# New step placement for every stage of the four rows, and another set of 42 GpSimd-driven scan steps

**Profiler page.** One profiled execution on the slowest core, in us unless ns is written; L12 is line 12 of the kernel. 1 busy time (PEld: TensorE's weight loads), 2 busy tenths in 40 slices (PEclk: granted clock), 3 DMA queues, 4 the chain that ended last, 5 costly groups with the idle time before them and its releaser, 6 DMA issues. The chain is left out here.

```text
span 571.3 us, 6141 instructions; the slowest of 8 cores (565.0 to 571.3 us)
## 1 busy us (share of the span) xinstructions
PE 453.3 (79%) x2136; PEld 315.6 (55%) x2136; DVE 489.3 (86%) x391; ACT 357.6 (63%) x507; POOL 414.8 (73%) x192
## 2 busy tenths in 40 slices
PE   5792765899899696677988895787899789785886
PEld 4261644577457584456535782564645567453774
DVE  3728768899978988989989899799998994999994
ACT  3576258677849816767859933665997852781620
POOL 1003877948697985895769976665989996989981
PEclk9876566788779797989979796798998989988899
DMA  6669500001367400100157700100049701000001
GB/s 168 200 169 306 189 0 7 31 1 37 89 225 229 120 20 18 37 1 1 38 184 231 247 20 18 37 2 0 1 83 328 251 20 56 1 0 1 0 1 37
DMA packets 17742, 48.64 MB, mean 85 GB/s; under 512 B 1776, under 2 KB 11440, under 8 KB 13744
## 3 DMA queue, kind: packets, MB, share of 16 engines
q1 hardware_dynamic: 17712, 48.26, 27.0%
HBM read 41.96 MB, written 6.29 MB: 84 GB/s over the span
## 5 line engine op out<-in xcount | busy, mean ns | idle before, releaser
L1010 POOL TENSOR_TENSOR h<-h,BC 128x1024 f32<-128x1024 f32 x127 | 297.9, 2361 | 49.0 <-DVE h L941 48.8
L941 DVE TENSOR_TENSOR_SCAN h<-decay,drive 128x1024 f32<-128x1024 f32 x88 | 200.3, 2276 | 4.6 <-ACT decay L780 2.5
L606 PE MATMUL yT<-eye,h 128*128 128x128 f32 x1024 | 149.3, 298 | 41.1 <-POOL h L1010 27.0
L606 PEld LDWEIGHTS yT<-eye,h 128*128 128x128 f32 x1024 | 131.2, 154 | 81.1 <-issue 41.4
L925 DVE TENSOR_TENSOR drive<-du_p,BC 128x1024 f32<-128x1024 f32 x88 | 108.2, 1230 | 19.4 <-DMA BC<-rows_out 11.4
L780 ACT ACTIVATE decay<-DELTA,negA 128x511 f32<-128x511 f32 x176 | 114.9, 710 | 0.1
L941 DVE TENSOR_TENSOR_SCAN h<-decay_p,h 128x1024 f32<-128x1024 f32 x40 | 91.2, 2279 | 6.8 <-POOL h L1025 3.4
L780 ACT ACTIVATE decay_p<-DELTA,negA 128x511 f32<-128x511 f32 x80 | 51.8, 680 | 31.3 <-DVE h L941 31.2
L495 PE MATMUL general<-XNT,W_g 128*128 128x512 f32 x96 | 57.2, 737 | 14.4 <-ACT HG L626 7.1
L633 ACT ACT_TABLE_LOAD x52 | 66.7, 1283 | 1.6 <-PEq L1095 0.7
L1025 POOL TENSOR_TENSOR h<-XC,BC 128x1024 f32<-128x1024 f32 x21 | 49.4, 2352 | 19.7 <-PE yT L606 19.7
(11 more groups left out here) (88 smaller groups left out, 421.1 us busy)
## 6 DMA issues: line engine op xcount, KB each, us to landing
BC<-rows_out SPq DMA_DIRECT2D x31, 1024.0 KB, 6.9
rows_out<-xp_rows SPq DMA_DIRECT2D x4, 512.0 KB, 4.4
XHT<-out SPq DMA_DIRECT2D x4, 512.0 KB, 3.5
out<-XHT SPq DMA_DIRECT2D x8, 256.0 KB, 2.1
CPRE<-x SPq DMA_DIRECT2D x3, 512.0 KB, 9.4
out<-CPRE SPq DMA_DIRECT2D x3, 512.0 KB, 3.0
W_in<-w_in SPq DMA_DIRECT2D x2, 512.0 KB, 9.4
BC<-rows_out SPq DMA_DIRECT2D x2, 512.0 KB, 6.6
```

The lines of the kernel that those rows point to most:

```text
L606: last = pe.matmul(yT[:, t * P:(t + 1) * P], h[:, (STEPS * b + s) % H_RING, j, t * P:(t + 1) * P], eye[:, :], is_transpose=True, start=(pa ...
L941: nc.vector.tensor_tensor_scan(h[:, g % H_RING, :, :].rearrange("p a b -> p (a b)"), decayed.rearrange("p a b -> p (a b)"), driven.rearran ...
L1010: nc.gpsimd.tensor_tensor(hs, hs, BC[:, n, 2:4, :], ALU.mult).then_inc(weighted, 1)
```

**Timings so far.**

| quantity | value |
|---|---|
| time, median of 2 runs | 572.86 us (569.53 to 576.19) |
| profiled execution, its own time | 573.13 us |
| its span (slowest of 8 cores; all 565.0 to 571.3) | 571.3 us |
| VectorE busy | 489.3 us (86%) |
| TensorE busy | 453.3 us (79%) |
| GpSimd busy | 414.8 us (73%) |
| ScalarE busy | 357.6 us (63%) |
| ScalarE table loads | 52, 66.7 us in all |

**Task.**

```python
def step(h, inp):                       # mamba scan over L = 512, D_INNER 512, D_STATE 16
    dt_t, B_t, C_t, u_t = inp
    dA = jnp.exp(dt_t[..., None] * A)
    h = h * dA + (dt_t * u_t)[..., None] * B_t[:, None, :]
    y = jnp.einsum('bdn,bn->bd', h, C_t)
    return (h, y)

# _mamba(xn): xz = xn @ W_in; xi, z = split(xz); xc = silu(causal_conv(xi) + conv_b)
#   dt_lo, Bm, Cm = split(xc @ W_xp); delta = softplus(dt_lo @ W_dt + dt_bias); A = -exp(A_log)
#   y = scan(step) + xc * D_skip; return (y * silu(z)) @ W_out
# _L0_attn_ref(x, ...): return _mamba(_layernorm(x, ln_g, ln_b), ...) + x
# _L0_ffn_ref(x, ...):  h = silu(x @ wg.T) * (x @ wu.T); return h @ wd.T   (int weights * 1/127)
x = L0_attn_x                            # (32, 512, 256) float32
xn = _layernorm(x, axis=-1)
x = x + _L0_attn_ref(xn, ...) + _L0_ffn_ref(xn, ...)
return x
```

**Patch.** All four tables get new numbers, and rows 2 and 3, which shared the same numbers, now differ. What a stage computes and which engine does it stay as they are. POOL_PAIRS, which lists for each row and tile the pairs whose drive GpSimd makes, goes from 40 steps (8, 11, 10, 11 by row) to 42 (10, 10, 11, 11). Each table entry is (TensorE, ScalarE, VectorE, GpSimd); a step of the first row below 0 stands ahead of the first scan step, and there only the order counts. The tables are cut to the entries that matter here.

```diff
--- before.py
+++ after.py
 FIRST_PLAN = {
-    ("STATS", 0): (None, None, -42, None), ("RSTD", 0): (None, None, None, -46.3),
...
-    ("LN", 1): (-19.3, -3.9, None, None), ("LN2", 0): (-42.7, -40, None, None),
-    ("LN2", 1): (-34.4, -36.5, None, None), ("XI", 0): (-28.5, -30, -27.2, None),
-    ("XI", 1): (-27.3, -26.5, -26, None), ("XI", 2): (-26.5, -23.5, -16.6, None),
-    ("XI", 3): (-25.3, -23.5, -16, None), ("Z", 0): (-13.3, -5.5, None, None), ("Z", 1): (-6, 1, None, None),
...
-    ("DT", 0): (-15.1, -10.3, None, None), ("DT", 1): (-9.9, -9, None, None), ("DT", 2): (-7.1, -4.5, None, None),
-    ("DT", 3): (0, 3.1, None, None), ("XC3", 0): (None, -4.8, None, None), ("ZCOPY", 0): (None, 15.6, None, None),
...
-    ("DIRECT", 3): (None, 25.1, None, None), ("GATE", 0): (3.2, 7.1, None, None),
-    ("GATE", 1): (3.4, 10.2, None, None), ("GATE", 2): (7, 11.8, None, None), ("GATE", 3): (9.7, 13.7, None, None),
...
-    ("FFNSILU", 0): (None, 25.6, None, None), ("UP", 0): (20.5, None, 24.2, None),
...
-    ("WARM", 2): (-70, None, None, None), ("WARM", 3): (-55.4, None, None, None), ("DUP", 0): (None, -5, None, None),
...
-    ("INTS", 0): (None, None, -13.8, None),
+    ("STATS", 0): (None, None, -48.5, None), ("RSTD", 0): (None, None, None, -11.2),
...
+    ("LN", 0): (-23.5, -18.1, None, None), ("LN", 1): (-16.1, -0.7, None, None),
+    ("LN2", 0): (-65.3, -57.2, None, None), ("LN2", 1): (-42.1, -49.2, None, None),
+    ("XI", 0): (-33.7, -40.2, -46.7, None), ("XI", 1): (-32.8, -38.9, -25.7, None),
+    ("XI", 2): (-31.6, -24.7, -25.7, None), ("XI", 3): (-29.1, -24.6, -25.7, None), ("Z", 0): (-16.5, -5, None, None),
+    ("Z", 1): (-6.5, -0.7, None, None), ("Z", 2): (-0.9, 7.2, None, None), ("Z", 3): (7.5, 12.3, None, None),
...
+    ("XP", 0): (-25.7, None, None, None), ("XP", 1): (-25, -19.1, None, None), ("DT", 0): (-18.7, -13.4, None, None),
+    ("DT", 1): (-11.3, -13, None, None), ("DT", 2): (-11.3, -11.6, None, None), ("DT", 3): (-7.6, -5.5, None, None),
...
+    ("GATE", 0): (-3.5, 0.6, None, None), ("GATE", 1): (-3.5, 0.7, None, None), ("GATE", 2): (-3.5, 1.7, None, None),
+    ("GATE", 3): (12.1, 15, None, None), ("GATE", 4): (16.6, 20.5, None, None), ("GATE", 5): (17.9, 21.3, None, None),
+    ("FFNSILU", 0): (None, 23.8, None, None), ("UP", 0): (21.4, None, 24.5, None),
...
+    ("WARM", 3): (-76.8, None, None, None), ("DUP", 0): (None, -0.4, None, None), ("DUP", 1): (None, 6.7, None, None),
+    ("DUP", 2): (None, 16.4, None, None), ("DUP", 3): (None, 24.3, None, None), ("INTS", 0): (None, None, -2, None),
...
 }
 SECOND_PLAN = {
-    ("STATS", 0): (None, None, -26.2, None), ("RSTD", 0): (None, None, None, -26.8),
-    ("NORM", 0): (None, None, -25.5, None), ("XN", 0): (None, -23.5, None, None),
...
-    ("XN2", 0): (None, None, -21.6, None), ("LN", 0): (-24.9, -20.4, None, None),
...
-    ("LN2", 1): (-21.3, -18, None, None), ("XI", 0): (-21, -17, -17, None), ("XI", 1): (-19.2, -13.3, -16.3, None),
-    ("XI", 2): (-19, -13, -15.5, None), ("XI", 3): (-19, -13, -15.5, None), ("Z", 0): (-19.2, -13.1, None, None),
...
-    ("XP", 0): (-12.7, None, None, None), ("XP", 1): (-11.8, -6.3, None, None), ("DT", 0): (-9.5, -4.5, None, None),
-    ("DT", 1): (-8, -3.5, None, None), ("DT", 2): (-4.3, -1.4, None, None), ("DT", 3): (-2.7, 2.5, None, None),
...
-    ("TURN", 2): (24.2, 29.1, None, None), ("TURN", 3): (33, 38.7, None, None), ("OUT", 0): (33.2, None, None, None),
-    ("OUT", 1): (37.4, None, None, None), ("OUT", 2): (34.3, None, 37.8, None), ("OUT", 3): (37.6, None, 40.5, None),
...
+    ("STATS", 0): (None, None, -25.1, None), ("RSTD", 0): (None, None, None, -25.2),
+    ("NORM", 0): (None, None, -23.6, None), ("XN", 0): (None, -19.4, None, None),
...
+    ("XN2", 0): (None, None, -21.8, None), ("LN", 0): (-24, -19.2, None, None), ("LN", 1): (-23.7, -18.9, None, None),
...
+    ("XI", 0): (-19.8, -16.7, -16.2, None), ("XI", 1): (-19.4, -16.7, -16.2, None),
+    ("XI", 2): (-18.2, -14.3, -16, None), ("XI", 3): (-18.2, -14, -15.5, None), ("Z", 0): (-18.9, -15.5, None, None),
...
+    ("XP", 0): (-11.9, None, None, None), ("XP", 1): (-10.9, -7.8, None, None), ("DT", 0): (-10.4, -6, None, None),
+    ("DT", 1): (-5.8, -4, None, None), ("DT", 2): (-5.8, -4, None, None), ("DT", 3): (-0.3, 3.8, None, None),
...
+    ("OUT", 0): (32.3, None, None, None), ("OUT", 1): (37.1, None, None, None), ("OUT", 2): (35.5, None, 38.8, None),
+    ("OUT", 3): (38.2, None, 40, None), ("DUP", 0): (None, 0, None, None), ("DUP", 1): (None, 7.3, None, None),
...
 }
 THIRD_PLAN = {
-    ("STATS", 0): (None, None, -26.2, None), ("RSTD", 0): (None, None, None, -26.8),
-    ("NORM", 0): (None, None, -25.5, None), ("XN", 0): (None, -23.5, None, None),
...
-    ("XP", 0): (-12.7, None, None, None), ("XP", 1): (-11.8, -6.3, None, None), ("DT", 0): (-9.5, -4.5, None, None),
-    ("DT", 1): (-8, -3.5, None, None), ("DT", 2): (-4.3, -1.4, None, None), ("DT", 3): (-2.7, 2.5, None, None),
...
-    ("TURN", 2): (24.2, 29.1, None, None), ("TURN", 3): (33, 38.7, None, None), ("OUT", 0): (33.2, None, None, None),
-    ("OUT", 1): (37.4, None, None, None), ("OUT", 2): (34.3, None, 37.8, None), ("OUT", 3): (37.6, None, 40.5, None),
...
+    ("STATS", 0): (None, None, -27.5, None), ("RSTD", 0): (None, None, None, -28),
+    ("NORM", 0): (None, None, -25.8, None), ("XN", 0): (None, -23.1, None, None),
...
+    ("XP", 0): (-10.7, None, None, None), ("XP", 1): (-10.1, -5.4, None, None), ("DT", 0): (-8.3, -4.3, None, None),
+    ("DT", 1): (-7.8, -3.7, None, None), ("DT", 2): (-1.3, 1.5, None, None), ("DT", 3): (0, 2.7, None, None),
...
+    ("TURN", 3): (33.1, 37.4, None, None), ("OUT", 0): (32.5, None, None, None), ("OUT", 1): (35.7, None, None, None),
+    ("OUT", 2): (35, None, 37.5, None), ("OUT", 3): (36.9, None, 40, None), ("DUP", 0): (None, 0.8, None, None),
...
 }
 LAST_PLAN = {
...
-    ("DOWN", 0): (21.8, None, None, None), ("DOWN", 1): (22.3, None, None, None),
-    ("DOWN", 2): (26.5, None, None, None), ("DOWN", 3): (33.1, None, None, None),
-    ("YGATE", 0): (None, None, 10.7, None), ("YGATE", 1): (None, None, 17.5, None),
-    ("YGATE", 2): (None, None, 25, None), ("YGATE", 3): (None, None, 33.9, None),
-    ("TURN", 0): (14.2, 19.5, None, None), ("TURN", 1): (19.7, 22.5, None, None),
-    ("TURN", 2): (24.3, 29.3, None, None), ("TURN", 3): (38.2, 40.9, None, None),
-    ("OUT", 0): (27.9, None, None, None), ("OUT", 1): (30.7, None, None, None), ("OUT", 2): (38.3, None, 38, None),
-    ("OUT", 3): (40.7, None, 48.4, None), ("DUP", 0): (None, -0.7, None, None), ("DUP", 1): (None, 10.9, None, None),
...
+    ("UP", 5): (19.6, None, 23.4, None), ("DOWN", 0): (24.6, None, None, None), ("DOWN", 1): (25.8, None, None, None),
+    ("DOWN", 2): (25.9, None, None, None), ("DOWN", 3): (29.4, None, None, None),
+    ("YGATE", 0): (None, None, 9.7, None), ("YGATE", 1): (None, None, 19.6, None),
+    ("YGATE", 2): (None, None, 25.1, None), ("YGATE", 3): (None, None, 35.6, None),
+    ("TURN", 0): (22, 25.3, None, None), ("TURN", 1): (22.2, 25.8, None, None), ("TURN", 2): (24.9, 29.5, None, None),
+    ("TURN", 3): (47, 71.9, None, None), ("OUT", 0): (28.3, None, None, None), ("OUT", 1): (42.9, None, None, None),
+    ("OUT", 2): (53.6, None, 37.6, None), ("OUT", 3): (57.6, None, 55.4, None), ("DUP", 0): (None, 0.7, None, None),
...
 }
@@ -207,10 +206,10 @@
 
 
 POOL_PAIRS = [
-    [(4,), (0, 2, 4), (0, 5), (3, 7)],
-    [(0, 3), (0, 1, 4, 6), (0, 4), (2, 4, 7)],
-    [(0, 3), (2, 4), (0, 3, 6), (2, 4, 6)],
-    [(1, 3), (0, 1, 2, 3, 6), (4, 6), (1, 4)],
+    [(), (1, 5, 7), (0, 3, 5), (0, 1, 3, 6)],
+    [(0, 2, 4), (4, 7), (1, 5), (2, 4, 6)],
+    [(3, 6), (2, 4, 6), (0, 1, 3, 7), (0, 4)],
+    [(0, 5, 6), (3, 6), (1, 3, 4, 6), (2, 6)],
 ]
 
 
```

More of the change, by code:

```diff
@@ L38 @@
 FIRST_PLAN = {
-    ("STATS", 0): (None, None, -42, None), ("RSTD", 0): (None, None, None, -46.3),
-    ("NORM", 0): (None, None, -35.3, None), ("XN", 0): (None, None, -34.8, None),
-    ("SUM", 0): (None, -35.7, None, None), ("SUM", 1): (None, -24.5, None, None),
-    ("SUM", 2): (None, -24.5, None, None), ("SUM", 3): (None, -23.8, None, None),
[11 rows of a table removed]
-    ("DIRECT", 1): (None, 4.4, None, None), ("DIRECT", 2): (None, 12.3, None, None),
-    ("DIRECT", 3): (None, 25.1, None, None), ("GATE", 0): (3.2, 7.1, None, None),
@@ L56 @@
-    ("GATE", 1): (3.4, 10.2, None, None), ("GATE", 2): (7, 11.8, None, None), ("GATE", 3): (9.7, 13.7, None, None),
-    ("GATE", 4): (14, 19.2, None, None), ("GATE", 5): (17, 22.7, None, None),
[3 rows of a table removed]
[L61 to L68, removed]
-    ("WARM", 2): (-70, None, None, None), ("WARM", 3): (-55.4, None, None, None), ("DUP", 0): (None, -5, None, None),
-    ("DUP", 1): (None, 7.1, None, None), ("DUP", 2): (None, 16, None, None), ("DUP", 3): (None, 25.6, None, None),
@@ L71 @@
-    ("INTS", 0): (None, None, -13.8, None),
+    ("STATS", 0): (None, None, -48.5, None), ("RSTD", 0): (None, None, None, -11.2),
```

(118 more changed lines are left out.)

**After the run.** New time over old: 0.9376, so faster.

| quantity | before | after |
|---|---|---|
| time, median | 573.55 us (10 runs, 569.53 to 576.52) | 537.32 us (11 runs, 535.88 to 540.73) |
| ratio, 95% interval | | 0.9376 (0.9345 to 0.9406) |
| span of the slowest core (all cores) | 571.3 us (565.0 to 571.3) | 535.5 us (531.1 to 535.5) |
| VectorE busy, idle | 489.3, 82.0 us | 479.5, 56.0 us |
| TensorE, GpSimd, ScalarE busy | 453.3, 414.8, 357.6 us | 461.5, 419.8, 347.8 us |

A forecast was written before the change was run, and what follows sets the result against it. It took VectorE to bound the kernel, busy 489 of 571 us. Its terms, -2.5 - 4 + 2 = -4.5 us and perhaps 2 us from other waits, made 572.9 - 6.5, about 566 us, range 555 to 578 us.

The forecast's parts named there:

- VectorE bounds the kernel, 45 us of the middle can be gained: VectorE is busy 489 of 571 us; about 45 of its 82 idle us lie in the middle, where reordering can gain.
- Perhaps 2 us from the other waits spread differently: Beyond the terms counted one by one, other waits spread differently would give perhaps 2 us.
- Two drives fewer, -2.5 us: Two more scan steps driven by GpSimd take 2 x 1.23 = 2.5 us of drive work from VectorE.
- The second row's norm, -4 us: Norm two steps behind its statistics instead of one; may remove most of VectorE's 4.1 us wait for rstd.
- The start, +2 us: First drive waits for ScalarE's copy of du, begins 3 to 4 us later; part comes back in the next steps.
- The tail keeps its shape: At the kernel's end, one half product replaces another ahead of the last TURN, so the tail stays alike.
- The slower way: Four rows each wait 4 us more, GpSimd falls behind: about 584 us; chance of over 2% slower 0.1.

**Why the prediction was wrong.**

The forecast was 566 us, 555 to 578; measured were 537.3 us.

**The main cause.** The gain comes from the stage tables and the GpSimd-driven steps together. With the new steps in rows 1 to 3 and the old tables the kernel took 1.0385 of the time before; with the new tables and the old steps in rows 1, 2 and 4 it took 0.9876; with both 0.9376. So the two parts together gain 6.2%, and neither gives it alone. By stretches (us, medians of the cores; left out where a mixed kernel doesn't mix):

| tables, steps | row 1, its four tiles | row 2 | row 3 | row 4 |
|---|---|---|---|---|
| old, old | 40.0, 33.0, 32.5, 35.1 | 133.0 | 130.2 | 122.0 |
| old, new | 36.7, 38.2, 35.5, 41.7 | 135.8 | 139.3 | |
| new, old | 31.5, 40.4, 32.5, 33.5 | 132.9 | | 120.2 |
| new, new | 32.8, 31.0, 28.8, 32.6 | 124.4 | 121.2 | 115.8 |

Only in the first tile do the new tables gain as much alone.

Why they clash is shown for one tile. Each engine runs its own fixed order, and decay_p, the decays of the GpSimd-driven steps, is a single buffer: ScalarE can fill it for such a step only when the scan of the one before has ended. Moving three GpSimd-driven steps of the first row's second tile from pairs 1, 5, 7 to 0, 2, 4 in the kernel after, with their number kept, put such a step just ahead of the next row's first norm (XN) and the silu of Z in ScalarE's order. Both came 8.5 us later, VectorE stood 7.2 us for the silu, the tile went from 31.0 to 40.4 us, and the kernel took 8.3 us more. ScalarE's wait for decay_p over the whole execution marks both mixed kernels: 62.8 us with only the steps changed and 56.3 us with the new tables and old steps, against 31.2 before and 34.1 after.

The same two numbers, 31.2 and 34.1, say what stays open. The old tables and old steps fit each other in this respect as well as the new ones do, so waits for decay_p tell why the mixed kernels lose, and not why the new pair beats the old one by 36 us. That gain is 26 us of VectorE's waits, spread over OUT, the convolution, the norms, the load of BC and GpSimd's drives, and 9.8 us of its busy time; no run takes rows 2 to 4 apart stage by stage.

**VectorE bounds the kernel, 45 us of the middle can be gained.** Right as the place of the gain: in the middle, without the first 70 us and the last 31, its idle time fell from 45 to 20 us. But its busy time isn't fixed by the work either, and fell by 9.8 us.

**"Perhaps 2 us from the other waits spread differently".** This step failed, and it is most of the miss. In all, the sum took 4 us from VectorE's idle time (4 for the norm, 2 here, less 2 for the start), and 26.0 us went: 22 of the 29 us by which the forecast was off. Nearly all of the rest is busy time, 9.8 us less where the sum had 2.5. No single wait is large: ahead of OUT's sum 10.3 us before and 6.2 after, of the convolution 7.6 and 4.7, of the second norm 5.3 and 1.7, of scans that wait for GpSimd's drives 3.4 and none. The page before had a hint in a line of another engine: GpSimd's drives stood 40.8 us behind TensorE's adds into yT, which fell to 16.7 us after the change and rose to 60.8 with only the steps changed. It is a hint and no proof: with the new tables and old steps that wait was 22.0 us, and the kernel gained only 1.2%. ScalarE's wait for VectorE's shifts, ahead of the first norm (XN) of rows 2 to 4, fell too, from 13.2 to 0.7 us.

**Two drives fewer, -2.5 us.** Right as a term: VectorE's drives fell from 108.2 to 105.8 us. As a reason it is nearly irrelevant, since 42 such steps under the old tables made the kernel 22 us slower (595.4 us against 573.2).

**The second row's norm, -4 us.** Right in direction, too small. The 4.1 us wait for rstd is gone, and the small instructions around it became shorter in sum: over the four rows sum_scale and shifts took 10.1 us before and 2.6 after, norm_in's first half 1.8 and 4.1. That is 9.3 us on the slowest core by the rows; no run isolates it.

**The start, +2 us.** The sign was wrong. The first drive waited for ScalarE's copy of du, as said, and the first scan came 3.2 us later. But more came back than was lost: the first tile fell from 40.0 to 32.8 us, so the second began 4.0 us earlier than before. The prediction had one part of this, the waits for BC: 1.8 to 4.5 us a core ahead of later drives of the tile before, none after. It missed the other: ScalarE's skip product for the second tile moved ahead of the first scan step, and GpSimd no longer stood in its second du until 51.5 us. With that product alone moved early, the first tile took 36.5 us, but the kernel kept its time (ratio 0.9987), so it is a part of the gain only beside the rest.

**The tail keeps its shape.** Right: VectorE's last two waits are 1.19 and 4.23 us before, 1.19 and 4.22 us after.

**The slower way**, tiles with four GpSimd-driven steps holding GpSimd back and stages with too little room, didn't come about in the kernel after (GpSimd's waits for yT fell), but it has a real counterpart: the same steps under the old tables gave 595.4 us.

**What to carry to other kernels.**

When several engines run fixed orders, a new order can gain more than it seems when the bottleneck's waits are priced one by one. Read the idle time of the engines that feed the bottleneck too, but as a hint: of two long waits upstream one fell with the gain here (40.8 to 16.7 us), the other stayed (31.2 and 34.1 us). Choose which steps go to another engine together with where the other stages stand, above all when these steps share one buffer, and test a new placement as a whole before judging its parts: here the new steps made the old tables 3.8% slower, and the new tables 5% faster (from ratio 0.9876 to 0.9376, with the steps of rows 1, 2 and 4).

**What the runs showed of the hardware.**

In these traces tiny VectorE instructions on operands in SBUF often last until the GpSimd instruction beside them ends. Before, sum_scale on 128x4 began just behind the start of a GpSimd product and ended with it, 2.29 us; after, it began 0.09 us before the end of one (77.87 us and 1.27 for the first of two) and took 0.14 us (rows of the kernel before, then of the one after):

```profile
76.97 2.35 POOL L1010 TENSOR_TENSOR h<-h,BC 128x1024 f32<-128x1024 f32 x1
77.06 2.29 DVE L830 TENSOR_SCALAR sum_scale<-rstd 128x4 f32<-128x4 f32 x1 [4.07 <-POOL rstd L983]
```

```profile
70.82 2.37 POOL L1024 TENSOR_TENSOR h<-XC,BC 128x1024 f32<-128x1024 f32 x1
71.55 1.66 DVE L820 TENSOR_SCALAR norm_in<-moments 128x4 f32<-128x4 f32 x1
77.87 2.67 POOL L1000 TENSOR_TENSOR YGT<-DELTA,XC 128x512 f32<-128x512 f32 x2
79.05 0.14 DVE L829 TENSOR_SCALAR sum_scale<-rstd 128x4 f32<-128x4 f32 x1
```

The norm_in of the kernel after shows the same: 71.55 + 1.66 = 73.21 us, and the product ends at 70.82 + 2.37 = 73.19. The Trainium skill, SBUF — State Buffer, section "SBUF: two separate sides", says that the port pair which GpSimd shares with those VectorE instructions that run in a two-port mode or have two inputs in SBUF is an exclusive lock, held for a whole instruction. The ends in the trace, within 0.03 us of each other both times, agree with such a lock; which mode sum_scale and norm_in ran in, no trace here shows.

The tables also save 8 of ScalarE's 52 table loads, 1.28 us each. In the kernel after, one starts at 41.29 us and the next exponential at 42.59 us, 1.30 us later:

```profile
40.68 0.60 ACT L737 ACTIVATE du_p<-XC 128x512 f32<-128x512 f32 x1
41.29 1.28 ACT L632 ACT_TABLE_LOAD   x1
42.59 1.33 ACT L779 ACTIVATE decay<-DELTA,negA 128x511 f32<-128x511 f32 x2
```

The Trainium skill, ScalarE: Activation LUTs, section "What ACT_TABLE_LOAD costs", has 1283 ns for the load, which the trace shows, and 1380 ns more for a drain, which doesn't appear here; the measurement decides. The 10 us saved lie on an engine that is busy 65% of the span.
